# Two-layer cross attention on 8 cores: all context norms on VectorE, the output and first feed-forward weights split by GpSimd during layer 0's attention, layer 1's fourth key slot loaded with its values

**Profiler page.** The page is one execution under the profiler, slowest core; times in us unless marked ns, Lnnn a source line. Parts: engine busy times, 40 slices in busy tenths (PEclk is TensorE's granted clock), DMA queues, the critical chain, the costliest instruction groups (busy, mean ns, idle before and its releaser), DMA issues.

```text
span 657.3 us, 9353 instructions; the slowest of 8 cores (647.8 to 657.3 us)
## 1 busy us (share of the span) xinstructions
PE 562.9 (86%) x3511; PEld 414.2 (63%) x3511; DVE 368.9 (56%) x503; ACT 229.6 (35%) x440; POOL 188.3 (29%) x161
## 2 busy tenths in 40 slices
PE   2779898799989999999999968898779999999643
PEld 2756666577666666655555558898645666767522
DVE  5664647255757655446977954374564454557402
ACT  3522321223111111156877706562102333352240
POOL 1535306103140200020001103561242665875210
PEclk9798989799999999969999988898857999999855
DMA  8365424433338874284874035969079491300001
GB/s 253 124 204 140 185 55 171 123 133 97 135 118 239 255 175 129 65 201 103 224 168 154 1 129 160 265 173 229 39 203 246 96 197 61 129 1 1 9 1 37
DMA packets 49360, 89.21 MB, mean 136 GB/s; under 512 B 4815, under 2 KB 25423, under 8 KB 45149
## 3 DMA queue, kind: packets, MB, share of 16 engines
q1 hardware_dynamic: 49309, 88.55, 48.3%
HBM read 60.58 MB, written 27.93 MB: 135 GB/s over the span
## 4 chain that ended last, share of the span: by engine, by line
PE 53%; DVE 9%; DMA 7%; ACT 5%; POOL 3%; issue 3%; SPq 1%; POOLq 0%; ACTq 0%; DVEq 0%
PE ctx_acc L763 16%; PE att_pair L1283 10%; PE att_outs L1239 10%; DMA ffn_raw<-w2T 3%; PE att_pair L1157 3%; POOL ffn_w_lo L1442 2%; PE ctx_tops L715 2%; ACT att_probs L1082 2%; PE recur_z L2013 2%; DMA att_k_stack<-k_lo 2%; PE out_acc L1347 1%; DVE att_fold L586 1%; PE ffn_y L1557 1%; DMA ffn_raw<-w1T 1%; PE att_sum_ps L1246 1%
## 5 line engine op out<-in xcount | busy, mean ns | idle before, releaser
L1082 ACT ACTIVATE att_probs<-att_pair 128x540 f32<-128x540 f32 x192 | 106.4, 624 | 80.7 <-PE att_pair L1283 78.2
L1283 PE MATMUL att_pair<-att_q_stack,att_k_stack 97*128 97x270 f32 (+2 forms) x512 | 92.3, 315 | 6.6 <-ACT att_probs L1082 5.3
L1283 PEld LDWEIGHTS att_pair<-att_q_stack,att_k_stack 97*128 97x128 f32 (+2 forms) x512 | 73.3, 199 | 32.8 <-ACT att_probs L1082 24.8
L1239 PE MATMUL att_outs<-att_probs,att_v 128*32 128x270 f32 (+1 forms) x768 | 74.8, 415 | 0.0
L1100 POOL TENSOR_TENSOR att_sums<-att_sums,att_probs 128x540 f32<-128x540 f32 x46 | 62.8, 1364 | 22.6 <-ACT att_probs L1082 18.8
L1100 DVE TENSOR_TENSOR att_sums<-att_sums,att_probs 128x1080 f32<-128x1080 f32 x46 | 59.6, 1295 | 15.2 <-ACT att_probs L1082 13.5
L1131 DVE TENSOR_TENSOR kept_x<-kept_x,att_pair 128x540 f32<-128x540 f32 x60 | 43.0, 717 | 33.5 <-PE att_pair L1157 31.7
L763 PE MATMUL ctx_acc<-ctx_w_hi,ctx_x_hi 128*128 128x512 f32 x128 | 57.3, 448 | 0.0
L1001 POOL MEMSET att_k_stack<- 1x2048 f32 (+1 forms) x14 | 25.2, 1801 | 110.0 <-DMA k_lo<-ctx_out_lo 60.6
L763 PE MATMUL ctx_acc<-ctx_x_hi,ctx_w_hi 128*128 128x512 f32 x128 | 54.0, 422 | 1.0 <-DVE ctx_out_lo L571 0.7
L586 DVE TENSOR_TENSOR ctx_fold<-ctx_fold,ctx_tops 128x1080 f32<-128x1080 f32 x30 | 38.3, 1278 | 26.2 <-PE ctx_tops L715 25.1
(11 more groups left out here) (247 smaller groups left out, 1005.7 us busy)
## 6 DMA issues: line engine op xcount, KB each, us to landing
k_lo<-ctx_out_lo SPq DMA_DIRECT2D x32, 256.0 KB, 2.3
v<-ctx_out_rows SPq DMA_DIRECT2D x32, 256.0 KB, 2.7
att_k_stack<-k_hi SPq DMA_DIRECT2D x32, 256.0 KB, 5.9
att_v<-v SPq DMA_DIRECT2D x8, 1024.0 KB, 11.5
att_k_stack<-k_hi SPq DMA_DIRECT2D x16, 512.0 KB, 10.0
ctx_x_in<-ctx SPq DMA_DIRECT2D x4, 1024.0 KB, 7.2
k_hi<-ctx_out_hi SPq DMA_DIRECT2D x16, 256.0 KB, 2.1
att_k_stack<-k_lo SPq DMA_DIRECT2D x16, 256.0 KB, 6.0
```

What stands on the lines that cost most here:

```text
L1082: act.activation(out, ring[X % len(ring)].rearrange("p (n t) -> p n t", n=2)[:, :, 0:TQ], ACT.Exp, scale=layer.scale).then_inc(self.probs_ ...
L1239: ins = pe.matmul(self.outs[h * HD:(h + 1) * HD, 0:TQ], self.v_sb[:, n % 2, kt, h * HD:(h + 1) * HD], new[:, h * TQ:(h + 1) * TQ], start=( ...
L1283: ins = pe.matmul(ring[X % len(ring)][:, h % 2 * TB:h % 2 * TB + TQ], k_st[s][0:rows, u * P:(u + 1) * P], q_st[s][0:rows, h, :], start=(s ...
```

**Timings so far.**

| what | value |
|---|---|
| median of 3 runs | 659.5 us (659.14 to 662.63) |
| profiled execution | 659.14 us, slowest core's span 657.3 us |
| spans of the 8 cores | 647.8 to 657.3 us |
| PE busy | 562.9 us (86%) |
| DVE busy | 368.9 us (56%) |
| ACT busy | 229.6 us (35%) |
| POOL busy | 188.3 us (29%) |
| DMA | 89.21 MB, mean 136 GB/s |

**Reference program.**

```python
# layer 0: B, Nq, Nk, D = 2, 1024, 2048, 512; 16 heads of 32; DFF 2048
q = layernorm(x, ln_q_g, ln_q_b) @ Wq.T
kv = layernorm(ctx, ln_kv_g, ln_kv_b) @ Wkv.T
attn = softmax(einsum('bhqd,bhkd->bhqk', q, k) * scale)
x = x + (attn @ v merged) @ Wo.T + bo
x = x + silu(x @ W1.T + b1) @ W2.T + b2
# layer 1: 8 heads of 64 over the same context
x = x + mha(layernorm(x, g1, beta1), layernorm(ctx, g1, beta1))
U = (layernorm(x, g2, beta2) @ W_in.T + b_in) @ Bmat
s = silu(s @ A.T) + u_t          # over the tokens, state of 64
x = x + states @ Cmat + (probs.mean(1) @ W_prog.T + b_prog)
```

**Patch.** In the context stage VectorE normalizes all four tiles of every block; before, GpSimd took the last two of blocks 2 to 4. Block 2 is loaded one group earlier, its statistics come one group earlier, and so do the low parts of the value weights. A "row" step no longer goes with its "turn" step: each takes a place of its own, and each group of the last values now has two places. In attention 0 GpSimd instead of VectorE splits the output weights (now in block 2, unit 9, where it was block 3, unit 10) and the first feed-forward weights (block 3, unit 9, where it was behind unit 15). Layer 1 keeps VectorE, a unit earlier. In the feed-forward stage VectorE makes two of four low parts of every piece of the second weights but the first. In layer 1 the fourth key slot is loaded with the first values, ahead of the query stage.

```diff
-        self.stats_at = {at((self.K0, b, 2)): b + 1 for b in range(1, KB)}
+        self.stats_at = {at((self.K0, b, 1 if b == 1 else 2)): b + 1 for b in range(1, KB)}
...
-        self.load_at = {3: 2, at((self.V0, 1, 3)): 3, at((self.V0, 2, 3)): 4}
+        self.load_at = {2: 2, at((self.V0, 1, 3)): 3, at((self.V0, 2, 3)): 4}
...
-        self.low_at = {at((self.K0, 1, 1)): self.V0, at((self.V0, 2, 3)): self.K1, at((self.V0, 4, 3)): self.V1}
+        self.low_at = {at((self.K0, 1, 0)): self.V0, at((self.V0, 2, 3)): self.K1, at((self.V0, 4, 3)): self.V1}
...
-                places += [j] * (1 + j % 2)
-        kinds = [kind for kind, _, _ in self.steps]
-        self.tops_at, place = {}, iter(places)
-        for k, kind in enumerate(kinds):
-            if kind != "row":
-                j = next(place)
+                places += [j] * (1 + j % 2 if n == self.K1 else 2)
+        assert len(places) >= len(self.steps)
+        self.tops_at = {}
+        for k, j in zip(range(len(self.steps)), places):
             self.tops_at.setdefault(j, []).append(k)
...
-            if b > 1:
-                pool.wait_ge(self.rstd_done, b + 1)
-                for t in range(tiles // 2, tiles):
-                    pool.tensor_scalar(self.x_in[:, t, :], self.x_in[:, t, :], self.mv[:, t, 0:1], self.rstd[:, t:t + 1],
-                                       ALU.subtract, ALU.mult).then_inc(self.norm_done, 1)
...
-            for t in range(tiles if b < 2 else tiles // 2):
+            for t in range(tiles):
                 dve.tensor_scalar(x[:, t, :], x[:, t, :], self.mv[0:rows, t, 0:1], self.rstd[0:rows, t:t + 1],
...
-        self.LATE_UNIT = self.LOW_UNIT - 3
+        self.LATE_UNIT = self.NORM_UNIT + 1
...
     def load_first_values(self, sp):
+        self.load_keys(sp, range(self.EARLY, self.EARLY + 1))
         self.load_values(sp, 0)
...
         self.load_queries(sp, 1)
-        self.load_keys(sp, range(self.EARLY, self.EARLY + 1))
...
-                if not self.layer.sums_by_vector and u in self.POOLED[n]:
-                    self.add_up(pool, n, u)
+                if not self.layer.sums_by_vector:
+                    if u in self.POOLED[n]:
+                        self.add_up(pool, n, u)
+                    continue
+                if n == KC - 2 and u == self.LATE_UNIT:
+                    for stage in self.late:
+                        stage.split(pool)
+                if n == KC - 1 and u == self.LATE_UNIT and before is None:
+                    self.following.split_first(pool)
...
-                if n == KC - 1 and u == self.LATE_UNIT:
+                if n == KC - 1 and u == self.LATE_UNIT and not self.layer.sums_by_vector:
                     for stage in self.late:
                         stage.split(dve)
...
-            if n == KC - 1 and before is None and self.following is not None:
-                self.following.split_first(dve)
...
-    def low(self, eng, q):
+    def low(self, eng, q, parts=range(KC)):
 
         i, j = q % 2, q // 2
-        for k in range(KC):
+        for k in parts:
...
-            self.low(pool, q)
+            self.low(pool, q, (0, 1) if q > 1 else range(KC))
...
-            if f in self.split_at and self.split_at[f] % 2 == 0:
-                self.low(dve, self.split_at[f])
+            if f in self.split_at:
+                q = self.split_at[f]
+                self.low(dve, q, (2, 3) if q % 2 else range(KC))
```

**After the run.** New time over old: 0.9581, so faster.

The changed kernel takes 632.59 us (median, 631.36 to 633.69) against 659.6 us: a ratio of 0.9581 (95% interval 0.9547 to 0.9614), 27 to 28 us less.

A forecast was written before the change was run, and what follows sets the result against it. TensorE, busy 86% of the span, was taken to bound the kernel in every stage touched. Gains of 8.5 + 6 + 2.5 + 4.5 = 21.5 us on its path gave 638 us, range 629 to 647.

The forecast's parts named there:

- The context: Context stage: blocks ready sooner, load and statistics a group earlier, rows apart from turns; gain 8.5 us in all.
- A second size in the context: Context, block 2: four tiles normalized on VectorE take 2.76 us, so the block is ready 1.7 us sooner.
- Rows apart from turns: Context, before the rows: separate places take away most of TensorE's 3.0 us wait; gain 2 us.
- Splits by GpSimd: End of attention 0: GpSimd splits earlier, done about 382, before the weights are used near 389; gain 6 us.
- Feed-forward: Feed-forward stage: two of four low parts moved take 2.8 us off each GpSimd turn; gain 2.5 us.
- Keys of the fourth slot: Start of attention 1: with the keys loaded early only the queries' own way is left; gain 4.5 us.
- The rival, 664 us: Whole kernel: late GpSimd splits and held-up stored queries bring waits that eat all gain; 664 us, slower given chance 0.02.

**Why the forecast had the right direction, and too small a gain.**

The main cause of the measured 27 us is that VectorE now normalizes the context's blocks alone. That part by itself took the kernel from 659.6 to 645.0 us (ratio 0.9768), over half of the gain. It works twice: TensorE waits 8.0 us less for blocks 2 to 4 (9.5 to 1.5 us), and its clock no longer falls behind these waits (granted 1.00, before 0.74 to 0.84).

The forecast of 638 us came within 5.4 us of the measured time partly by luck. Its term for the context was about 10 us too small (8.5 forecast, 18.4 measured), and its other three were too large by about 5.5 us together: 6, 2.5 and 4.5 us were forecast for the splits, the feed-forward stage and the keys, and each put back alone cost 4.6, nothing and 2.9 us.

**The context, forecast 8.5 us.** The forecast said that the blocks would be ready sooner and counted the idle time saved. The waits were the right place (a further 3.6 us behind VectorE belong to the first block, which the change leaves as it was). They shrank by 9 us where the forecast's terms had 6.5. The step that failed is the price of a wait: it was taken as its idle time and nothing more. After idling 3.63 us TensorE ran matmuls of 128x512 in 0.63 us, not 0.39, and the mean granted clock was 0.78, 0.84 and 0.74 in the three stretches of 10 to 13 us around the waits, 1.00 after the change. With 42 useless matmuls put into the same waits, and no block ready sooner, the last turn of a block came 5.5 us earlier and the kernel took 651.4 us (ratio 0.9871); the other 3 us of those 8.5 came in later stages and are not explained. The forecast noticed slow matmuls only behind the wait at the end of attention 0. With load and statistics a group earlier and the rows, attention 0 began 18.4 us earlier in the median of the cores (281.65 to 263.25 us), over twice the forecast.

**A second size in the context.** The forecast put the normalization of four tiles on VectorE at 2.76 us, twice the 1.38 of two tiles. They took 1.92. The 1.38 belonged to two tiles done beside GpSimd, of which the second took 0.92 us; one tile took 0.55 us in the median. With GpSimd's tiles taken away and nothing else changed, none took over 0.55 us, so it was GpSimd's work beside it that made one slow. The Trainium skill, SBUF — State Buffer, section "Who interferes with whom", says that a tensor_scalar can enter modes that take the port pair which VectorE and GpSimd share, and that the later engine then waits for the whole instruction of the other. A GpSimd tile took about 2.2 us and VectorE lost 0.37, so a wait for the whole instruction is not what these rows show.

**Rows apart from turns, forecast 2 us.** Each "row" step (a transpose of what VectorE reduced) got a place of its own behind its "turn". TensorE's wait before them fell from 3.0 to 0.2 us, and with the rows joined again the stretch from the last turned block to attention 0 was 3.2 us longer. The place was right, the gain somewhat larger.

**Splits by GpSimd, forecast 6 us.** The forecast: VectorE's last reciprocals stand behind the load and split of the first feed-forward weights, and GpSimd can split earlier. Right in its mechanism. The stretch from the output projection to the feed-forward stage fell from 16.6 to 9.1 us, and the wait of 6.0 us to zero. With the splits back on VectorE that stretch was 7.1 us longer, but the kernel only 4.6 (637.3 us). The term took the saved wait as the gain and put the cost of the splits to VectorE at nothing. Some of it is likely given back in attention 0, where VectorE's sums take 2.03 us (8.12 for four) instead of 1.28 while GpSimd subtracts; that stage was 0.9 us longer in the median, within what the cores differ by. The same page of the Trainium skill says that a VectorE operation with two inputs in SBUF contends with a GpSimd operation that reads SBUF. The trace agrees: GpSimd's subtractions took 2.3 us in the median here, and 1.39 us (their mean) in the feed-forward stage before.

**Feed-forward, forecast 2.5 us gain.** The forecast: with two of four low parts of a piece on VectorE, GpSimd frees the buffer 2.8 us sooner and ScalarE waits less. Wrong: the stage became 1.1 us longer in the median of the cores (54.6 to 55.7 us). The step took 2.8 us of GpSimd's time as time won. The four parts were done about 1.8 us sooner, and VectorE works in order: it now waits up to 5.9 us for the late piece, then needs 2.6 to 2.9 us for two low parts that took 0.62 us each before, and h's low part stands behind, for which TensorE waits 2.7 us. With GpSimd making all four again the kernel took 632.5 us (ratio 0.9592 against 0.9581), the wait for h gone and that behind ScalarE 4.8 instead of 2.8 us on the slowest core of each. The share is worth nothing that these runs can tell from zero.

**Keys of the fourth slot, forecast 4.5 us.** The forecast: loaded ahead of the queries, the keys no longer keep TensorE waiting. Right in its mechanism, too large in its size. The wait of 4.7 us for them is gone, and it is back (4.9 us) with the slot loaded behind the queries, where the stretch from the query stage to attention 1's input product took 44.9 to 46.9 us instead of 40.1 to 43.1. That stretch became 5.0 us shorter on the slowest core but 3.0 in the median of the cores (45.35 to 42.4), and the late keys cost the kernel about 2.9 us. Why the stretch gives less than the wait is open.

**The rival, 664 us,** in which GpSimd's splits come late and the key transfer holds up the queries, did not come: GpSimd was done with the first feed-forward weights at 365.3 us (360.27 + 5.00), 6 us before they were used.

**What to carry to other kernels.**

Price a wait of TensorE by the granted clock of the stretch behind it, too: here 8.0 us less of waits brought 14.4. When work is moved to an engine that works in order, look at what stands behind it in that engine's queue, and whether the two engines that share it slow each other. A test with useless matmuls in a wait tells the clock's part from the wait's.

**What the runs showed of the hardware beyond the forecast.**

- Matmuls whose result nobody reads kept the clock at 1.00 over waits of 2.8 to 3.6 us, and the context stage ended 5.5 us earlier; the kernel became 8.5 us faster in all.
- GpSimd needed 2.2 us for a 128x512 tensor_scalar with two column operands, VectorE 0.54 to 0.55, a factor of four. For subtractions of the same size (1.39 and 0.62 us) it was 2.2.
- VectorE and GpSimd, each subtracting or adding two SBUF operands, slowed each other: sums 1.28 to 2.03 us, subtractions 1.39 to 2.3 us.
- The first tile that VectorE normalized beside GpSimd took 0.55 us and the second 0.91 to 0.92; without GpSimd beside it all sixteen took 0.54 to 0.55.
- The start of attention 0 ran at granted clocks from 0.54 to 1.00 on the eight cores of one execution of the kernel before, and at 1.00 on six of eight with filled waits, with the DMA engines busy 0.98 and 0.94 of the time on the two cores shown. What decides it is open.
